# Mixture-of-experts stages: tiles gathered from plain token rows through one-hot slot tables, the tile loop written out, the gate by one silu activation

## The diff under test

- `place` now calls `invert` for each choice: VectorE splits each token's slot into a tile and a row, makes one-hot tables of both in bf16, TensorE multiplies them (16 products into one bank), and VectorE makes of the result `token_of`, the token that belongs in each row of each tile. Padding rows name token 0.
- The token rows are stored once, unsorted, to `token_rows` in HBM during `ffn_inputs`. GpSimd gathers each tile by one indirect DMA straight into the ring of four; the scatters, `sorted_x`, its zero fill and the tile loads of SyncE go. In layer 2 the fetches of the first choice's results alternate with the gathers of the last 16 tiles.
- The loop over tiles is written out on all engines.
- ScalarE computes Silu, and VectorE multiplies once; the factor of one half goes from all gates (`half_gate` becomes `tg["f", 0]`). `sh_t` and `t_buf` take the place of `sh_a` and `a_buf` in the shared branch and in the tiles. The constant table `small` grows by 129 columns.

```diff
+        token_of = sb("token_of", [P, max(TILES.values())], I32)
 
         sets = [(l, k) for l in CHOICES for k in range(CHOICES[l])]
-        sorted_x, sorted_y = ({(l, k): nc.dram_tensor(f"sorted_{n}_{l}_{k}", (SET * P, P), F32, kind="Internal").ap()
-                               for l, k in sets} for n in "xy")
+        sorted_y = {(l, k): nc.dram_tensor(f"sorted_y_{l}_{k}", (SET * P, P), F32, kind="Internal").ap() for l, k in sets}
+        token_rows = {l: nc.dram_tensor(f"token_rows_{l}", (T, P), F32, kind="Internal").ap() for l in CHOICES}
...
-            sp.wait_ge(s_zeros, 1)
-            for rows in sorted_x.values():
-                sp.dma_start(rows.rearrange("(n p) d -> p n d", p=P), over(stage[:, 0, 0:P], SET))\
-                    .then_inc(s_w["zero"], 16)
 
 
...
-        def place(v, ch, choices, both, counted):
+
+
+
+        in_row = kv[:, 0:1024].bitcast(BF16).rearrange("p (b r) -> p b r", b=NB)
+        in_tile = kv[:, 1024:1024 + NB * SET].bitcast(BF16).rearrange("p (b m t) -> p b m t", b=NB, m=2)
+        inverse_bank = 3
+
+        def invert(v, ch, k, slot_of, seen, done):
+
+            tile, row = kv[:, 1408:1408 + NB], kv[:, 1424:1424 + NB]
+            ch.link(v.tensor_scalar(tile, slot_of, 1.0 / P, 0.5 / P - 0.5, ALU.mult, ALU.add))
+            ch.link(v.tensor_scalar(tile, tile, ROUND, None, ALU.add))
+            ch.link(v.tensor_scalar(tile, tile, ROUND, None, ALU.subtract))
+            ch.link(v.scalar_tensor_tensor(out=row, in0=tile, scalar=-float(P), in1=slot_of, op0=ALU.mult, op1=ALU.add))
+            if k:
+                v.wait_ge(done, k)
+            here = kv[:, 1440:1440 + NB * SET].rearrange("p (b t) -> p b t", b=NB)
+            ch.link(v.tensor_tensor(here, over(tiles_row, NB), bc(tile, SET), ALU.is_equal))
+            ch.add(v.tensor_tensor(in_tile[:, :, 0, :], here, bc(iota[:, 0:NB], SET), ALU.mult))
+            ch.link(v.tensor_scalar(in_tile[:, :, 1, :], here, own_row, None, ALU.mult))
+            for c in range(NC):
+                v.tensor_tensor(part(in_row, c), over(iota, TPC), chunk_row(row, c), ALU.is_equal).then_inc(seen, 1)
+            v.wait_ge(done, k + 1)
+            found = ps[inverse_bank][:, 0:2 * SET].rearrange("p (m t) -> p m t", m=2)
+            tokens = kv[:, 1440:1440 + SET]
+            ch.link(v.tensor_copy(tokens, found[:, 1, :]))
+            ch.link(v.scalar_tensor_tensor(out=tokens, in0=found[:, 0, :], scalar=float(P), in1=tokens,
+                                           op0=ALU.mult, op1=ALU.add))
+            ch.link(v.tensor_copy(token_of[:, k * SET:(k + 1) * SET], tokens))
+
+        def chunk_row(row, c):
+            return bc(row[:, c * TPC:(c + 1) * TPC], P)
+
+        def find_tokens(pe, k, seen, done):
+
+            for b in range(NB):
+                if b % TPC == 0:
+                    pe.wait_ge(seen, NC * k + b // TPC + 1)
+                ins = pe.matmul(ps[inverse_bank][:, 0:2 * SET], in_row[:, b, :],
+                                in_tile[:, b].rearrange("p m t -> p (m t)"), start=(b == 0), stop=(b == NB - 1))
+            ins.then_inc(done, 1)
+
+        def place(v, ch, choices, both, counted, seen, found):
 
 
...
+                invert(v, ch, k, stat[:, 10, :], seen, found)
 
...
+                    rows = xn[:] if layer == 2 else work2
+                    if layer == 2:
+                        sp.wait_ge(s_xn, NC)
+                    else:
+                        sp.wait_ge(s_rows, 1)
+                    sp.dma_start(token_rows[layer].rearrange("(b p) d -> p b d", p=P), rows)\
+                        .then_inc(s_tokens[layer], 16)
 
...
+                    for k in range(CHOICES[layer]):
+                        find_tokens(pe, k, s_seen, s_found)
 
...
-                for j in range(-1, 2 * GROUP):
-                    step(j, j % GROUP, has_of(j))
-                with eng.Fori(0, nt // GROUP - 3) as i:
-                    for r in range(GROUP):
-                        step(GROUP * i + (2 * GROUP + r), r, has_of(2 * GROUP + r))
-                for j in range(nt - GROUP, nt + 3):
+                for j in range(-1, nt + 3):
                     step(j, j % GROUP, has_of(j))
 
             with nc.Block() as block:
                 @block.gpsimd
                 def _(g):
-                    g.wait_ge(s_w["zero"], 16 * len(sets))
-                    for k in range(choices):
-                        for b in range(NB):
-                            at = k * NB + b
-                            g.indirect_dma_start(sorted_x[layer, k],
-                                                 bass.IndirectOffsetOnAxis(ap=slots[:, at:at + 1], axis=0),
-                                                 rows[:, b, :], None).then_inc(s_sc[k], 16)
-                    for k in range(choices):
-                        g.wait_ge(s_st[k], 16 * (SET // GROUP))
-                        for b in range(NB):
-                            if layer == 0 and b == NB // 2:
-                                norm_c.gpsimd(g)
-                            if layer == 2 and k == 1 and b in (10, 14):
-                                norm_x.power(g, (b - 10) // 4)
-                            at = k * NB + b
-                            g.indirect_dma_start(back[k][:, b, :], None, sorted_y[layer, k],
-                                                 bass.IndirectOffsetOnAxis(ap=slots[:, at:at + 1], axis=0))\
-                                .then_inc(s_back[k][b // TPC], 16)
+                    def fetch(j):
+                        if j >= GROUP:
+                            g.wait_ge(s_t, j - GROUP + 1)
+                        g.indirect_dma_start(tile_in[:, j % GROUP, :], None, token_rows[layer],
+                                             bass.IndirectOffsetOnAxis(ap=token_of[:, j:j + 1], axis=0))\
+                            .then_inc(s_in[j % GROUP], 16)
+
+                    def fetch_back(k, b):
+                        if b == 0:
+                            g.wait_ge(s_st[k], 16 * (SET // GROUP))
+                        at = k * NB + b
+                        g.indirect_dma_start(back[k][:, b, :], None, sorted_y[layer, k],
+                                             bass.IndirectOffsetOnAxis(ap=slots[:, at:at + 1], axis=0))\
+                            .then_inc(s_back[k][b // TPC], 16)
+
+                    g.wait_ge(s_tokens[layer], 16)
+                    for j in range(nt):
+                        fetch(j)
+                        if choices == 2 and j >= nt - NB:
+                            fetch_back(0, j - (nt - NB))
+                    for b in range(NB):
+                        if layer == 0 and b == NB // 2:
+                            norm_c.gpsimd(g)
+                        if layer == 2 and b in (10, 14):
+                            norm_x.power(g, (b - 10) // 4)
+                        fetch_back(choices - 1, b)
...
-                    def load(k, j, r, first=False):
-
-                        if not first:
-                            sp.wait_ge(s_t, j + (k * SET - GROUP + 1))
-                        sp.dma_start(tile_in[:, r, :], tile_rows(sorted_x[layer, k], j)).then_inc(s_in[r], 16)
-
                     def store(k, j):
                         sp.wait_ge(s_yc, j + (k * SET + GROUP))
-                        to = sorted_y[layer, k][bass.ds(j * P, GROUP * P), :]
-                        sp.dma_start(to.rearrange("(t p) d -> p t d", p=P), results[:, bass.ds(j + k * SET, GROUP), :])\
-                                .then_inc(s_st[k], 16)
+                        to = sorted_y[layer, k][j * P:(j + GROUP) * P, :]
+                        sp.dma_start(to.rearrange("(t p) d -> p t d", p=P), results[:, j + k * SET:j + k * SET + GROUP, :])\
+                            .then_inc(s_st[k], 16)
 
                     for k in range(choices):
-                        sp.wait_ge(s_sc[k], 16 * NB)
-
-                        for q in range(2):
-                            for r in range(GROUP):
-                                load(k, q * GROUP + r, r, first=(k == 0 and q == 0))
-                            if k:
-                                store(k - 1, SET - (2 - q) * GROUP)
-                        with sp.Fori(0, SET // GROUP - 2) as i:
-                            for r in range(GROUP):
-                                load(k, GROUP * i + (2 * GROUP + r), r)
-                            store(k, GROUP * i)
-                    for q in range(2):
-                        store(choices - 1, SET - (2 - q) * GROUP)
+                        for q in range(SET // GROUP):
+                            store(k, q * GROUP)
...
-                                s.activation(sh_t[:, h, :], ps[2 * h][:], ACT.Tanh, scale=0.5).then_inc(s_sact, 1)
+                                s.activation(sh_t[:, h, :], ps[2 * h][:], ACT.Silu).then_inc(s_sact, 1)
...
-                                s.activation(t_buf[:, k, :], biased[:, k, 0:256], ACT.Tanh, scale=0.5).then_inc(s_act, 1)
```

(74 more changed lines are left out.)

## The computation

```python
# layer 0: one expert by sigmoid of its logit, and a shared expert
_swiglu = lambda x, wg, wu, wd: jax.nn.silu(x @ wg) * (x @ wu) @ wd      # 128 -> 256 -> 128
y = _swiglu(x * sigmoid(top1), rt_gate[e], rt_up[e], rt_down[e]) + _swiglu(x, sh_gate, sh_up, sh_down)
# layer 2: two experts, softmax of their logits; LoRA terms folded into the weights
y = sum_k gates[k] * ((silu(x @ W1[e_k] + b1[e_k]) * (x @ W3[e_k] + b3[e_k])) @ W2[e_k] + b2[e_k])
# layer 3: two choices with a capacity; one expert is computed for a token
y = gelu((x @ w2[e]) * (x @ w1[e])) @ w3[e]
```

## Where the time went without the edit

| | |
|---|---|
| time, median of 3 runs | 1430.84 us (1429.38 to 1431.51) |
| the profiled execution: its time, its span | 1430.45 us, 1428.6 us |
| busy: PE, DVE, ACT, POOL | 71%, 59%, 40%, 36% of the span |
| mean granted TensorE clock | 0.821 of full speed |
| indirect DMAs on GpSimd: scatters, fetches back | 64 of median 0.958 us, 64 of 0.944 us; 0.30 us between two |
| from issue to landing: scatter, fetch back | median 2.2 us, 2.5 us |
| load of one tile (64 KB), of layer 2's bias rows (2 MB) | 1.8 us, 8.7 us to landing |
| zero fill of `sorted_x` | 4 DMAs of 1.5 MB |

### Its profile

How to read it: one execution, slowest core, us unless ns; L and a number is a source line. 1 busy time by engine, 2 the same in 40 slices (tenths; PEclk the granted TensorE clock), 3 DMA queues, 4 the chain that set the end, 5 groups by cost and what they waited for, 6 DMA issues and landing times. The chain is left out here.

```text
span 1428.6 us, 24832 instructions
## 1 busy us (share of the span) xinstructions
PE 1008.3 (71%) x8406; PEld 713.0 (50%) x8407; DVE 840.2 (59%) x1707; ACT 576.7 (40%) x1661; POOL 512.3 (36%) x484
## 2 busy tenths in 40 slices
PE   4499399149999966655995299817947999972291
PEld 2266355137777743553664155404626777752150
DVE  3276645766555585694765266755775666646132
ACT  3155124135444523133552255413543666660160
POOL 2242140533333464022431532154424666640404
PEclk9599589559999955865995599957987999985596
DMA  9600012120000000000000222210000000000122
GB/s 330 203 2 2 11 47 63 40 88 1 1 1 2 2 17 0 9 30 1 2 2 1 105 74 77 69 29 1 1 2 1 2 2 2 2 1 0 45 59 74
DMA packets 56700, 50.06 MB, mean 35 GB/s; under 512 B 4649, under 2 KB 51121, under 8 KB 55777
## 3 DMA queue, kind: packets, MB, share of 16 engines
q1 hardware_dynamic: 52352, 38.81, 8.9%
q0 software_dynamic: 4096, 8.40, 2.0%
q10 hardware_dynamic: 144, 1.43, 0.3%
HBM read 30.79 MB, written 17.83 MB: 34 GB/s over the span
## 5 line engine op out<-in xcount | busy, mean ns | idle before, releaser
L749 DVE TENSOR_REDUCE kv<-bank 128x8 f32<-128x1024 f32 x96 | 117.0, 1224 | 85.3 <-PE bank L649 85.3
L820 ACT ACTIVATE work<-bank 128x1024 f32<-128x1024 f32 x96 | 98.4, 1025 | 134.9 <-PE bank L658 134.9
L649 PE MATMUL bank<-kv,qT 32*128 32x512 f32 x384 | 113.3, 720 | 34.0 <-POOL kv L621 34.0
L300 PE MATMUL bank<-small,xn 128*128 128x128 f32 x144 | 33.9, 410 | 120.3 <-DVE xn L258 71.8
L2015 POOL TENSOR_TENSOR work<-work,tiny 128x512 f32<-128x512 f32 x64 | 66.4, 1040 | 123.1 <-DVE tiny L1921 123.0
L1392 POOL DMA_INDIRECT kv<-sorted_y,slots x48 | 47.1, 982 | 175.6 <-DMA sorted_y<-kv 162.1
L629 POOL TENSOR_TENSOR kv<-kv,small 128x512 f32<-128x512 f32 x48 | 50.1, 1043 | 152.8 <-DVE kv L757 152.8
L285 POOL TENSOR_TENSOR stat<-stat 128x4 f32<-128x4 f32 x52 | 52.9, 1037 | 142.9 <-DVE stat L251 137.4
L2478 ACT ACTIVATE work<-bank,tiny 128x128 f32<-128x128 f32 x256 | 92.1, 429 | 15.3 <-DVE tiny L2416 15.3
L300 PEld LDWEIGHTS bank<-small,xn 128*128 128x128 f32 x144 | 27.0, 217 | 125.2 <-issue 43.3
L658 PE MATMUL bank<-kv 32*128 32x256 f32 x512 | 76.8, 418 | 0.5 <-ACT work L820 0.5
(11 more groups left out here) (361 smaller groups left out, 2860.2 us busy)
## 6 DMA issues: line engine op xcount, KB each, us to landing
sorted_x<-stage SPq DMA_DIRECT2D x4, 1536.0 KB, 13.5
oT_s<-sorted_x SPq DMA_DIRECT2D x96, 64.0 KB, 1.8
sorted_y<-kv SPq DMA_DIRECT2D x24, 256.0 KB, 2.3
arena_a<-in_l_w_dram SPq DMA_DIRECT2D x2, 1024.0 KB, 7.5
work<-in_l_rows_dram SPq DMA_DIRECT2D x1, 2048.0 KB, 8.7
small<-in_small_dram ACTq DMA_DIRECT2D x1, 1395.5 KB, 6.3
two_T<-in_ctxT_dram SPq DMA_DIRECT2D x1, 1024.0 KB, 11.2
arena_a<-in_l_gate_dram SPq DMA_DIRECT2D x1, 1024.0 KB, 9.1
```

The costliest lines, as they stand in the source:

```text
L300: ins = pe.transpose(ps[bank][:, t * P:(t + 1) * P], src[:, c * TPC + t, :], ident[:])
L649: ins = pe.matmul(ps[g], qT[rows(g), blk(b)], km[b % 2][rows(g), :], start=True, stop=True)
L749: v.tensor_reduce(at, banks[:, 2 * h:2 * h + 2, :].rearrange("p g (j k) -> p g j k", j=4), AX_X, ALU.max, negate=True).then_inc(s_mx, 1)
L820: s.activation(prob[b % 2][:, h * 1024:(h + 1) * 1024], banks[:, 4:6, :].rearrange("p g k -> p (g k)"), ACT.Exp, scale=scale)\
```

## Forecast, written ahead of the run

The prediction took waits before the first tiles and the tile pace, set by TensorE in layer 0, as what counts; added inversions, fetches and tables against removed scatters, loop and gating summed to -23 us: 1408 us, range 1394 to 1424.

## Timing with the edit

New time over old: 0.9755, so faster.

The changed kernel takes 1395.47 us (1394.79 to 1396.97) where the kernel before takes 1430.95 us: ratio 0.9755, 95% interval [0.9738, 0.9772], or 35 us (33 to 37) less. The profiled execution took 1394.79 us, its span is 1392.8 us.

What follows compares the result with a forecast made beforehand.

Steps and rivals of the forecast that it cites:

- the list of what goes away: Expert stages: scatters and a load -20 in layer 3, about 18 in layer 2, loop -10, VectorE's gating step -10.
- The inversions: Ahead of the tiles: fourteen short VectorE operations in a chain plus products, some 6.6 us, four times: +26.4 us.
- First tile in layer 3: Layer 3's first tile needs one gather in place of sixteen scatters and a load: -20 us.
- In layer 2, forecast -18: Layer 2's first tile gains about 18 us until VectorE can use it, the bias rows' load arriving last.
- The bias rows, taken for the last to arrive: Layer 2, before the first tile: the load of the bias rows, 8.7 us, becomes the last to arrive.
- Layer 0, forecast nothing: Layer 0's first tile: the shared branch runs beside the scatters, so nothing waits long; no gain counted.
- The loop written out: Tile loop of the expert stages: without it 15 groups of four tiles lose about 0.7 us each: -10 us.
- The gate by silu: Layer 2's tiles: VectorE no longer delays the bias by its gating step: -10 us.
- The 1.5 us that the prediction set aside for the tables: ScalarE's changes of activation table: perhaps +1.5 us.
- The alternation with the fetches in layer 2: Last sixteen tiles of layer 2: gathers alternate with result fetches, 2.52 us a tile where TensorE needs 1.75: +7 us.
- The strongest case for slower: Gathers beside busy VectorE take 2.59 us; 112 pace tiles at 2.9 us, about 1500 us; slower overall given 0.06.

## Afterwards

### Why the prediction was right in its direction, and what it missed

The prediction was 23 us less; the kernel became 35 us faster (1430.95 to 1395.47 us), just inside its range from 1394 to 1424. **The main cause of the measured gain is one that it did not have: the zero fill of `sorted_x` at the start of the kernel.** SyncE took 20.9 us to issue its four DMAs of 1.5 MB at the end of the first block, and the block ended on all engines only when SyncE had passed it, so every computing engine stood still from about 30 to 49 us; the first attention's first product went from 52.40 to 34.03 us. Issued instead beside the first attention, with the same bytes in the same time, the fill let the otherwise unchanged kernel run in 1409.55 us, 20.5 us less (17 to 24); put back at its old place into the changed kernel it cost 22 us. Its bytes cost nothing that is seen: beside the attention the DMA engines were as full until 55 us, and the span fell by 19.7 us, as much as the first product came sooner.

The failing step is the list of what goes away. The prediction looked at the three expert stages only and did not price a removed operation far ahead of them. The profile before had it. In its second slice the DMA engines moved 203 GB/s, and among the page's costliest groups the score products show 34.0 us of idle time behind GpSimd's masked keys, 22.75 us of it in the one wait that ends at 52.4 us:

```profile
L649 PE MATMUL bank<-kv,qT 32*128 32x512 f32 x384 | 113.3, 720 | 34.0 <-POOL kv L621 34.0
```

In its section "Rules for kernel authors" the Trainium skill's page "DMA: Bandwidth & Descriptors" says that spreading DMAs over issuing engines brings no bandwidth and only saves the sequencer's issue time. No run here issued the fill from another engine. Moved to a later block on the same engine it took as long to issue (20.6 us against 20.9), and what was won was the wait for that issue.

Point by point, the other terms. Where a part was put back or left out alone, the difference has about 3.5 us of uncertainty either way.

- **The inversions, forecast +26.4 us: measured +23.5** (5.8 for each, from the counting product to the tile table, in four inversions). The step holds. The four one-hot compares cost 0.63 us each, where 0.69 had been put.
- **First tile in layer 3, forecast -20: measured -21.4. In layer 2, forecast -18: -16.6.** In layer 3 the step holds: one gather took 2.63 us of issue beside VectorE's two long operations, as the first scatter had, and PE's first tile came 4.2 us after its start, where it had been 25.5. In layer 2 the size came out near, but not by the way that was forecast, and that is luck. The bias rows, taken for the last to arrive (8.7 us), were not: issued at 790.7 us with 9.0 us to land, they were there at 799.7, and the first bias addition, at 801.55 us, waited for PE's product. Two other things held the first tiles. PE's first product came 5.8 us after GpSimd had finished issuing the gather, against 1.6 us in layer 3, while the 2 MB of bias rows were on their way; that these held the gather back wasn't tried. And PE ran the first large product slowly, 2.07 us for what takes 1.02 later: the granted clock in the first 12 us of the tiles was 0.58 of full speed, the lower of its levels (1.2 of 2.4 GHz) for most of it, after 10 us of idle PE. So the first three tiles came 2.79 us apart, in the changed kernel as before.
- **Layer 0, forecast nothing: measured -1.7** up to the first tile, as the shared branch covers the gathers as it had covered the scatters.
- **The loop written out, forecast -10: worth 4.4 us** (1 to 8), by putting the loop back alone on TensorE, ScalarE and VectorE (1400.4 us). In layer 0 a round of four tiles fell from 7.96 to 7.29 us. From first to last tile it is 3.4 us in layer 0, of which 1.4 are a lower clock in the first three steps and not the loop, 2.3 in layer 2 and 1.1 in layer 3, together more than the times show (the profiled executions are 6.1 us apart). Against the kernel before, layer 3's gain is not seen, since in the changed kernel its first four steps take 1.1 us more (10.63 against 9.51; granted clock 0.58 against 0.70 in the first 12 us). The forecast took the 0.8 us of one round in layer 0 for all rounds of all layers, and even that round only fell from 7.72 to 7.32 us in the changed kernel, as silu made these tiles slower: written out and with tanh it took 6.94.
- **The gate by silu, forecast -10 in layer 2: about 1.6 us**, by putting tanh back (1396.32 us), which is within the uncertainty, so no gain is shown. The mechanism was there: VectorE no longer delayed the bias addition, which now waits 0.28 us for PE. But the step of a tile fell from 1.97 to 1.88 us and not to 1.75, since PE comes next; from layer 2's first to its last tile it is 3.2 us less (98.30 against 101.45). Against that, layer 0's last twenty steps take 1.2 us more with silu (35.9 against 34.7), and silu needs a table that the functions around it do without: ScalarE now loads tables nine times, before five, at 1.28 us each. One of the four new loads lies between layer 0's last tile and layer 2's first, a stretch that is 2.3 us longer than with tanh (566.8 against 564.5); another stands ahead of layer 2's first gate. The load itself put the work behind it off by 1.4 us; what does the rest wasn't found. The Trainium skill, "ScalarE activation tables: per-element evaluation and per-set limits" (section "What a function is on this engine"), puts functions of different sets one load of 1283 ns apart; the trace agrees, with 1.28 us for each load. The 1.5 us that the prediction set aside for the tables were too little.
- **The alternation with the fetches in layer 2, forecast +7: measured 7.9**, by leaving the fetches out (1388.07 us; the profiled executions are 6.7 apart), 6.0 of them between the first and the last tile. The step holds: a gather and a fetch together take GpSimd 2.49 us a tile, PE needs 1.88, and once the lead of the gathers is used up (from a gather's start to its tile's first product it is 7.0 us at tile 31 and 2.7 at tile 39), the last eight tiles come at 2.66 us. The size is luck in part: sixteen tiles at 2.52 us in place of 1.75 would be 12 us, but half of them were covered by the lead. It also swallows part of what the loop and silu gained in this layer, as tiles 0 to 31 gained 4.8 us and all 48 only 1.2.
- **The strongest case for slower, gathers of 2.6 us beside a busy VectorE, did not come**: of 96 gathers the mean is 0.980 us; only the first two of layer 3, beside operations of 128x2048, took 2.63 and 1.88. Its price was too low as well: 112 issues at 2.9 us are 325 us, some 140 more than the tiles take, so about 1550 us and not 1500.

The sum of measured terms: -20.5 (fill) +23.5 (inversions) -39.7 (first tiles) -4.4 (loop) -1.6 (silu) +7.9 (fetches) = -34.8, against the 35 us measured. That it comes so close is luck in part, as four of these terms have about 3.5 us of uncertainty each; the stretches of the two traces, which do add up, are -18.4 (start) +23.5 -39.7 -4.2 (all between first and last tiles) +2.9 (all else) = -35.9, with spans that are 35.8 us apart. The gathering alone, as a design, is worth 9 us (4 either way), the difference between the kernel before with only the fill moved (ratio 0.9857) and the changed kernel with loop and tanh put back (0.9794). By the traces it costs 4 us up to the first tile in layer 0, where an inversion is added and the scatters were hidden, and pays 5 us in layer 2 and 16 in layer 3. That the prediction came inside its range rests on errors that partly cancel: the fill's 20 us missed, the loop and the gate together taken for 20 where they brought 6.

Left open: why a round of the loop costs 0.7 us in layer 0 and 0.3 in layers 2 and 3, and why silu slows layer 0's tiles.

### What to carry to other kernels

When a change removes an operation, look up where that operation is issued, even when it is far from the stage in question and only writes zeros. A large DMA issued at the end of a block can hold the block's end, and every engine with it, for as long as its issue takes: 5 us for 1.5 MB here, with the DMA engines still busy with earlier loads. Such DMAs belong beside work on other engines; here that took their cost away. And before a gain in the rhythm of a pipeline is counted, ask who comes next: a step freed of one engine's 0.42 us gave back 0.09, and a loop whose tiles are fed by one issuing engine goes no faster than that engine's instructions for a tile, 2.49 us for two indirect DMAs.

### What the runs showed of the hardware that was not expected

- Issuing four DMAs of 1.5 MB on SyncE's queue took 20.9 us (20.6 and 21.7 in two other runs), where their 6.3 MB alone need 18.1 us at the 347 GB/s that the DMA engines moved there. So the issue went at nearly the pace of the transfers, while three loads of 1 MB just ahead were issued in 0.55 to 1.14 us each.
- Back to back, indirect DMAs of 64 KB issue at 1.25 us each on GpSimd (0.94 and 0.30 between). One also took 0.94 us in the middle of layer 2's tiles, with VectorE busy for 59% of the time (17.7 of 30 us); but beside a 128x2048 VectorE operation one took 2.63 us.
